# Attention denominators inverted on GpSimd by a power and one Newton step instead of on VectorE

## The chip, the core and the metric

The kernel runs on one core of a Trainium2 chip. The metric is the time of one execution on the device in microseconds (us), the median of three runs. A core has five engines that work through streams of their own and meet at semaphores: TensorE (PE in the profile, its weight loads PEld), VectorE (DVE), ScalarE (ACT), GpSimd (POOL) and SyncE (SP, which issues DMAs).

## The reference, cut to what matters

The program is a decoder of two layers: attention, a linear cross attention, a feed-forward with low-rank parts, a state-space block, a second attention over a context, and a routed feed-forward, each with a residual sum and a layer norm. The change touches the two softmax attentions:

```python
scores = jnp.einsum('bhqd,bhkd->bhqk', q, k) / jnp.sqrt(jnp.float32(D_K))
attn = jax.nn.softmax(scores, axis=-1)
out = jnp.einsum('bhqk,bhkd->bhqd', attn, v)
out = out.transpose(0, 2, 1, 3).reshape(B, S, HIDDEN)
return jnp.einsum('bse,oe->bso', out, w_o)
...
scores = jnp.einsum('bhqdm,bhkdm->bhqkm', qh, kh) / math.sqrt(dk)
weights = jax.nn.softmax(scores, axis=3)
out = jnp.einsum('bhqkm,bhkdm->bhqdm', weights, vh)
out = jnp.transpose(out, (0, 2, 1, 3, 4)).reshape(b, s, dm)
return out @ Wo.T + bo
```

The batch is 8, a sequence 128 tokens, the width 512; the first attention has 32 heads of 16, the second 16 heads of 8 with 4 members each.

## The kernel before, in words

`attention0` and `attention1` are built alike. Each takes the batch in four pairs of sequences. `run` is a hardware loop of three turns and a last turn written out behind it. In a turn, `attend` works through NU score tiles of 128x512 (16 in the first attention, 32 in the second), and then the next pair is brought in (`enter`) and projected to its keys, queries and values (`project`). Only then the output projection of the present pair follows, in two halves. In the last turn there is no next pair, so the output projection comes right behind the products.

One score tile goes round the engines: TensorE multiplies (`scores`), VectorE takes the row maximum and subtracts it (peak, shifted), ScalarE takes the exponential (probs), TensorE transposes it (`turn`), ScalarE copies the transpose out of PSUM (probsT), and TensorE multiplies it with the values and with a matrix of ones (`values`). Sums and denominators so land side by side in one PSUM bank: columns 0 to 255 are the sums, 256 to 511 the denominators. There are two such banks (`ring_o`), and the output of a pair is made in four quarters, q = 0 to 3, one bank each.

A quarter is finished by three engines. ScalarE copies the sums to SBUF (`copy_sums`, lines 418 and 1876), waiting until the quarter two before is done (o_lo). VectorE inverts the denominators from PSUM into the same tile (`invert`, lines 481 and 1979), which also frees the bank; it does so between its score tiles, the third quarter ahead of `enter`, the fourth behind it. GpSimd (`divide_and_split`) multiplies sums and inverted denominators (lines 343 and 1791), rounds the result to the type that the matmul takes (oh, lines 348 and 1796) and subtracts to get the rest (ol, lines 351 and 1799, which counts up o_lo). The output projection waits for o_lo of the second quarter before its first half, and of the fourth before its second.

The order on each engine is that of the code; nothing else schedules it. The functions named `low`, `high` and `split_products` keep each operand in two parts of fewer bits, three matmuls for one product (line 226). In the last turn of the second attention VectorE runs the factors of the norm and then `skip`, which counts up the ring of score banks that the output projection takes its own banks from.

Of the kernel before, what the change touches and what calls it, by code (L numbers as in the profile page):

```python
# [13 lines left out]
P = 128  # L14
# [17 lines left out]
def nth(turn, per, k, given=0):  # L32

    return turn * per + k + 1 + given
# [43 lines left out]
def carry(eng):  # L78

    eng.nop(nofuse=True)  # L80
# [150 lines left out]
def constants(nc, c):  # L231

    def sb(name, shape, dt=F32):
        return c.enter_context(nc.sbuf_tensor(name, shape, dt))

    t = dict(
        ident=sb("ident", [P, P]), ones=sb("ones", [P, P]),
        head0=sb("head0", [P, 4]), member1=sb("member1", [P, 4]), group16=sb("group16", [P, 8]),
        group4=sb("group4", [P, 32]), block16=sb("block16", [P, P]), causal=sb("causal", [P, P]),
    )  # L240
    made = c.enter_context(nc.semaphore("constants_made"))
    masks = c.enter_context(nc.semaphore("masks_made"))
    ident, ones = t["ident"], t["ones"]
    with nc.Block() as block:

        @block.gpsimd
        def _(pool):
            nc.gpsimd.memset(ident[:, :], 0.0).then_inc(made, 1)
            nc.gpsimd.memset(ones[:, :], 1.0).then_inc(made, 1)
            pool.wait_ge(made, 2)  # L250

            nc.gpsimd.affine_select(out=ident[:, :], in_=ident[:, :], compare_op=ALU.not_equal, fill=1.0,
                                    base=0, pattern=[[-1, P]], channel_multiplier=1).then_inc(made, 1)
            nc.gpsimd.affine_select(out=t["causal"][:, :], in_=ones[:, :], compare_op=ALU.is_ge, fill=0.0,
                                    base=0, pattern=[[1, P]], channel_multiplier=-1).then_inc(made, 1)

        @block.vector
        def _(dve):
            dve.wait_ge(made, 4)


            nc.vector.tensor_reduce(t["head0"][:, :], ident[:, :].rearrange("p (h j d) -> p j h d", j=4, d=16),
                                    axis=AX.XY, op=ALU.add).then_inc(masks, 1)
            nc.vector.tensor_reduce(t["member1"][:, :], ident[:, :].rearrange("p (a m) -> p m a", m=4),
                                    axis=AX.X, op=ALU.add).then_inc(masks, 1)
            nc.vector.tensor_reduce(t["group16"][:, :], ident[:, :].rearrange("p (g d) -> p g d", d=16),
                                    axis=AX.X, op=ALU.add).then_inc(masks, 1)
            nc.vector.tensor_reduce(t["group4"][:, :], ident[:, :].rearrange("p (g d) -> p g d", d=4),
                                    axis=AX.X, op=ALU.add).then_inc(masks, 1)
            dve.wait_ge(masks, 4)  # L270
            nc.vector.tensor_copy(t["block16"][:, :].rearrange("p (g d) -> p g d", d=16),
                                  t["group16"][:, :].unsqueeze(2).to_broadcast([P, 8, 16])).then_inc(masks, 1)
            dve.wait_ge(masks, 5)
    return t


def attention0(nc, c, t, res, norm, x, w_attn, later):
# [5 lines left out]
    with ExitStack() as s:  # L283
# [3 lines left out]
        def sem(name):  # L287
            return c.enter_context(nc.semaphore("a_" + name))
# [27 lines left out]
        ring_s = Ring(banks[0:4], sem("s_filled"), sem("s_freed"), list(range(NU)) + pair("x", "out"),  # L316
                      list(range(SPARE)) + pair("x"))
        ring_o = Ring(banks[6:8], pv_done, sem("o_freed"), range(4))
        divided, copied, o_lo = sem("divided"), sem("copied"), sem("o_lo")
        STEPS = 2  # L320
        PRODUCTS, LAG, DEEP, GIVEN = NU // 2, 2, 4, 4
        ring_a = Ring(banks[4:6], sem("a_filled"), sem("a_freed"), list(range(NU)) + pair("k", "q", "v"),
                      pair("k", "q", "v"))
# [10 lines left out]
        def divide_and_split(pool, it, q):  # L334

            j, part = q // 2, slice(2 * (q % 2), 2 * (q % 2) + 2)
            toks = slice(j * P, (j + 1) * P)
            pool.wait_ge(ring_o.freed, nth(it, 4, q, 2))
            pool.wait_ge(o_lo, nth(it, 4, q - 1, 2))
            carry(pool)  # L340
            den = sums[:, q % 2, 2 * P:]
            carry(pool)
            nc.gpsimd.tensor_tensor(attn[:, :], sums[:, q % 2, 0:2 * P], den, ALU.mult).then_inc(divided, 1)
            pool.wait_ge(divided, nth(it, 4 * STEPS, STEPS * q + STEPS - 2))
            pool.wait_ge(ring_s.filled, nth(it, len(ring_s.uses), out_at + j, len(ring_s.first) - len(ring_s.uses)))
            carry(pool)
            src = attn[:, :].rearrange("p (e n) -> p e n", e=2)
            nc.gpsimd.tensor_copy(oh[:, part, toks], src).then_inc(divided, 1)
            pool.wait_ge(divided, nth(it, 4 * STEPS, STEPS * q + STEPS - 1))
            carry(pool)  # L350
            nc.gpsimd.tensor_tensor(ol[:, part, toks], src, oh[:, part, toks].bitcast(F32), ALU.subtract).then_inc(o_lo, 1)

        with nc.Block() as block:
# [31 lines left out]
            @block.scalar  # L385
            def _(act):
                act.sem_inc(ring_a.freed, 2)

                def high(dst, bank, j, done):
                    nc.scalar.activation(dst[:, :, j * P:(j + 1) * P], bank[:, :].rearrange("p (k n) -> p k n", k=KT),  # L390
# [22 lines left out]
                def attend(it, enter_next, project_next):  # L413
                    def copy_sums(q):
                        act.wait_ge(pv_done, nth(it, PRODUCTS, PRODUCTS // 4 * (q + 1) - 1, GIVEN))
                        act.wait_ge(o_lo, nth(it, 4, q - 2, 2))
                        carry(act)
                        nc.scalar.activation(sums[:, q % 2, 0:2 * P], ring_o.tiles[q % 2][:, 0:2 * P], ACT.Copy).then_inc(copied, 1)

                    for i in range(NU + 2):  # L420
                        if i >= 2:
# [22 lines left out]
            @block.vector  # L444
            def _(dve):
                dve.sem_inc(ring_s.freed, 4 + SPARE)
                dve.sem_inc(ring_o.freed, 2)
                dve.sem_inc(pv_done, GIVEN)
                dve.sem_inc(o_lo, 2)
                dve.sem_inc(probs_ready, 2)  # L450
# [24 lines left out]
                def attend(it, enter_next, project_next):  # L475
                    link = Chain(dve, chain, LINKS, it)

                    def invert(q):
                        dve.wait_ge(copied, nth(it, 4, q))
                        carry(dve)  # L480
                        nc.vector.reciprocal(sums[:, q % 2, 2 * P:], ring_o.tiles[q % 2][:, 2 * P:]).then_inc(ring_o.freed, 1)

                    for i in range(NU):
                        if isinstance(it, int) and 2 <= i < 2 * PAIRS:

# [6 lines left out]
                        nc.vector.tensor_tensor(shifted[:, i % 2].rearrange("p (h k) -> p h k", h=4), sc,  # L492
                                                peak[:, i % 2].unsqueeze(2).to_broadcast([P, 4, P]), ALU.subtract)\
                            .then_inc(ring_s.freed, 1)
                        if i % 4 == 2 and i >= 10:
                            invert(i // 4 - 2)
                    invert(2)
                    enter_next()
                    invert(3)
                    if isinstance(it, int):  # L500
                        norm.factors(dve, 0, EARLY)
                    project_next()
# [1211 lines left out]
def attention1(nc, c, t, res, norm, ctx, w_qkv, w_oT, b_o, small, later):  # L1714
# [5 lines left out]
    with ExitStack() as s:  # L1720
        def sb(name, shape, dt=F32):
            return s.enter_context(nc.sbuf_tensor("c_" + name, shape, dt))

        def sem(name):
            return c.enter_context(nc.semaphore("c_" + name))
# [38 lines left out]
        ring_s = Ring(banks[0:4], sem("s_filled"), sem("s_freed"), list(range(NU)) + pair("x", "c", "v", "out"),  # L1764
                      list(range(SPARE)) + pair("x", "c", "v"))
        ring_o = Ring(banks[6:8], pv_done, sem("o_freed"), range(4))
        divided, copied, o_lo = sem("divided"), sem("copied"), sem("o_lo")
        STEPS = 2
        PRODUCTS, LAG, DEEP, GIVEN = NU // 2, 3, 8, 4
        ring_a = Ring(banks[4:6], sem("a_filled"), sem("a_freed"), list(range(NU)) + pair("k", "q"), pair("k", "q"))  # L1770
        FOLDS = 3 * KT
# [10 lines left out]
        def divide_and_split(pool, it, q):  # L1782
# [4 lines left out]
            pool.wait_ge(o_lo, nth(it, 4, q - 1, 2))  # L1787
            carry(pool)
            den = sums[:, q % 2, 2 * P:]
            carry(pool)  # L1790
            nc.gpsimd.tensor_tensor(attn, sums[:, q % 2, 0:2 * P], den, ALU.mult).then_inc(divided, 1)  # L1791
            pool.wait_ge(divided, nth(it, 4 * STEPS, STEPS * q + STEPS - 2))
            pool.wait_ge(ring_s.filled, nth(it, len(ring_s.uses), out_at + j, len(ring_s.first) - len(ring_s.uses)))
            carry(pool)
# [6 lines left out]
        with nc.Block() as block:  # L1801
# [42 lines left out]
            def _(act):  # L1844
# [26 lines left out]
                def attend(it, enter_next, project_next):  # L1871
                    def copy_sums(q):
                        act.wait_ge(pv_done, nth(it, PRODUCTS, PRODUCTS // 4 * (q + 1) - 1, GIVEN))
                        act.wait_ge(o_lo, nth(it, 4, q - 2, 2))
                        carry(act)
                        nc.scalar.activation(sums[:, q % 2, 0:2 * P], ring_o.tiles[q % 2][:, 0:2 * P], ACT.Copy).then_inc(copied, 1)

                    for i in range(NU + 2):
                        if i >= 2:
# [30 lines left out]
                act.wait_ge(w_in[3], 16)  # L1910
                nc.scalar.activation(wh["o"][:, :, :], raw[3], ACT.Copy).then_inc(w_hi, 1)
                act.sem_inc(ring_a.freed, 2)
                act.wait_ge(fold_freed, FOLDS + 2)
                act.wait_ge(set_up, 4)

# [3 lines left out]
            @block.vector  # L1919
            def _(dve):  # L1920
                dve.sem_inc(ring_s.freed, 4 + SPARE)
                dve.sem_inc(ring_o.freed, 2)
                dve.sem_inc(pv_done, GIVEN)
                dve.sem_inc(o_lo, 2)
                dve.sem_inc(probs_ready, 2)
# [47 lines left out]
                def attend(it, enter_next, project_next):  # L1973
                    link = Chain(dve, chain, LINKS, it)

                    def invert(q):
                        dve.wait_ge(copied, nth(it, 4, q))
                        carry(dve)
                        nc.vector.reciprocal(sums[:, q % 2, 2 * P:], ring_o.tiles[q % 2][:, 2 * P:]).then_inc(ring_o.freed, 1)  # L1979

                    for i in range(NU):
                        if isinstance(it, int) and 2 <= i < 2 * PAIRS:

# [8 lines left out]
                            .then_inc(ring_s.freed, 1)  # L1992
                        if i == NU // 2 and not isinstance(it, int):
                            normalize(it, it + 1)
                        if i % 8 == 0 and i >= 16:
                            invert(i // 8 - 2)
                    invert(2)
                    enter_next()
                    invert(3)
                    if isinstance(it, int):  # L2000
                        norm.factors(dve, 0, EARLY)
                    project_next()
# [455 lines left out]
```

## Time and profile before

| | |
|---|---|
| median of 3 runs | 2254.44 us (2253.81 to 2255.13) |
| the profiled execution, its own time | 2253.87 us |
| its span, first to last instruction | 2252.1 us |
| TensorE busy | 2104.8 us, 93% |
| VectorE busy | 1624.4 us, 72% |
| ScalarE busy | 1179.2 us, 52% |
| GpSimd busy | 932.1 us, 41% |
| first attention | about 0 to 243 us of the span |
| second attention | about 1835 to 2184 us |

Busy time of TensorE counts overlapping matmuls and is not the same as the engine at its peak. The rows of a timeline give the start, the duration, the engine and line, what is written from what, and in brackets how long the engine sat idle before it and who ended that wait. An instruction's successor can start a little before its shown end.

### The profile page before, as it was taken

What the parts mean: (1) busy time and instruction counts of PE and PEld (TensorE: products, weight loads), DVE (VectorE), ACT (ScalarE), POOL (GpSimd) and SP (SyncE); (2) the same over time, 40 slices, a digit from 0 to 9 for tenths busy, and PEclk for the clock granted to TensorE, in tenths of its full rate; (3) what the DMA queues carried; (4) which work ended last, traced back from release to release, by engine and by line L of the source; (5) the groups of instructions that cost most, each with busy time, mean ns of one, the idle gap of its engine ahead of it and who ended that gap; (6) DMA issues with size and microseconds to landing.
All of it is one profiled execution on the core that took longest, in us unless ns stands there. A gap on an engine that the chain in (4) does not pass through costs nothing. (4 is left out here: it accounts for less than half of the span.)

```text
span 2252.1 us, 43171 instructions
## 1 busy us (share of the span) xinstructions
PE 2104.8 (93%) x14464; PEld 1647.7 (73%) x14464; DVE 1624.4 (72%) x2392; ACT 1179.2 (52%) x1714; POOL 932.1 (41%) x675
## 2 busy tenths in 40 slices
PE   7998787999999999999999999999999879999977
PEld 5666665778878877878877877877887665775656
DVE  5666767886687687588588588588578558668678
ACT  4444413674575475376376277367356236566541
POOL 0111022583485386188188178168348200011021
PEclk9999988999999999999999999999999889999988
DMA  3000202111011011011011011011001020010000
GB/s 131 10 19 1 62 1 71 51 56 38 29 58 38 15 57 52 14 53 57 0 57 67 0 44 58 23 43 58 14 30 39 1 99 2 11 44 2 1 1 38
DMA packets 39445, 81.35 MB, mean 36 GB/s; under 512 B 8712, under 2 KB 10376, under 8 KB 39368
## 3 DMA queue, kind: packets, MB, share of 16 engines
q1 hardware_dynamic: 39288, 80.01, 10.6%
q8 instruction: 54, 0.88, 0.2%
q0 software_dynamic: 80, 0.26, 0.1%
q14 instruction: 23, 0.19, 0.0%
HBM read 77.37 MB, written 2.88 MB: 36 GB/s over the span
## 5 line engine op out<-in xcount | busy, mean ns | idle before, releaser
L1374 DVE SCALAR_TENSOR_TENSOR m_conv<-m_x,m_par,m_conv 128x508 f32<-128x508 f32 (+2 forms) x384 | 283.8, 739 | 25.6 <-ACT m_conv L1242 3.6
L1461 DVE TENSOR_TENSOR m_decay<-m_decay,m_cb 128x1024 f32<-128x1024 f32 x128 | 226.3, 1768 | 70.1 <-ACT m_decay L1318 70.1
L1213 POOL TENSOR_TENSOR m_yg<-m_yg,m_gate 128x512 f32 (+1 forms) x126 | 218.0, 1730 | 124.6 <-ACT m_gate L1330 109.8
L226 PE MATMUL m_x<-m_x_high,m_wih 128*128 128x512 f32 x512 | 221.0, 432 | 4.4 <-DVE m_conv L1374 4.4
L1498 DVE TENSOR_TENSOR m_ygl<-m_yg,m_ygh 128x512 fp32r<-128x512 f32 x128 | 88.6, 692 | 171.6 <-ACT m_ygh L1235 170.8
L1318 ACT ACTIVATE m_decay<-m_decay 128x1024 f32<-128x1024 f32 x128 | 136.0, 1062 | 143.0 <-DVE m_decay L1470 141.8
L1185 POOL TENSOR_TENSOR m_wil<-m_raw_in,m_wih 128x1024 fp32r<-128x1024 f32 x64 | 206.4, 3226 | 0.0
L1235 ACT ACTIVATE m_ygh<-m_yg 128x512 fp32r<-128x512 f32 x128 | 80.5, 629 | 240.3 <-PE m_y L226 233.7
L226 PE MATMUL m_y<-m_woh,m_ygh 128*128 128x512 f32 x512 | 203.0, 397 | 2.1 <-DVE m_ygl L1498 1.4
L226 PE MATMUL m_x<-m_x_high,m_wil 128*128 128x512 f32 x512 | 201.7, 394 | 0.0
L226 PE MATMUL m_y<-m_wol,m_ygh 128*128 128x512 f32 x512 | 200.5, 392 | 0.0
L226 PE MATMUL m_y<-m_woh,m_ygl 128*128 128x512 f32 x512 | 200.4, 391 | 0.0
L226 PE MATMUL m_x<-m_x_low,m_wih 128*128 128x512 f32 x512 | 200.2, 391 | 0.0
L226 PE MATMUL m_g<-m_x_high,m_wih 128*128 128x512 f32 x512 | 199.2, 389 | 0.0
L226 PE MATMUL m_g<-m_x_low,m_wih 128*128 128x512 f32 x512 | 199.2, 389 | 0.0
L226 PE MATMUL m_g<-m_x_high,m_wil 128*128 128x512 f32 x512 | 199.1, 389 | 0.0
L1221 POOL TENSOR_TENSOR m_squares<-m_squares,m_gate 128x512 f32<-128x512 f32 x128 | 166.0, 1297 | 12.0 <-DVE m_gate L1492 2.1
L1470 DVE TENSOR_SCALAR m_decay<-m_d 128x1024 f32<-128x1024 f32 x128 | 155.7, 1217 | 5.5 <-DVE m_cb L1386 5.5
L1185 POOL TENSOR_TENSOR m_ygl<-m_raw_bc,m_ygh 128x512 fp32r<-128x512 f32 x16 | 20.2, 1283 | 316.3 <-ACT m_ygh L1235 316.3
L1216 POOL TENSOR_TENSOR m_gate<-m_yg 128x512 f32 (+1 forms) x126 | 131.3, 1042 | 21.3 <-POOL m_yg L1213 13.2
L1791 POOL TENSOR_TENSOR c_mixer<-c_sums 128x256 f32<-128x256 f32 x16 | 11.8, 739 | 297.4 <-DVE c_sums L1979 297.4
L1662 PE MATMUL m_y<-m_decay,m_xdt 128*64 128x128 f32 x2048 | 127.6, 278 | 4.5 <-DVE m_decay L1461 4.5
(378 smaller groups left out, 5219.7 us busy)
## 6 DMA issues: line engine op xcount, KB each, us to landing
m_raw_in<-in_w_chunks SPq DMA_DIRECT2D x64, 512.0 KB, 3.3
m_raw_out<-in_w_out SPq DMA_DIRECT2D x64, 256.0 KB, 3.4
a_raw<-in_w_attn SPq DMA_DIRECT2D x4, 1024.0 KB, 9.8
m_raw_bc<-in_w_bc SPq DMA_DIRECT2D x8, 512.0 KB, 4.0
a_xin<-in_x SPq DMA_DIRECT2D x4, 512.0 KB, 3.9
res<-in_x SPq DMA_DIRECT2D x1, 2048.0 KB, 17.3
l_cin<-in_ctx SPq DMA_DIRECT2D x8, 256.0 KB, 2.7
m_diff_s<-cs_parts SPq DMA_DIRECT2D x128, 6.0 KB
```

The lines of the kernel that those rows point to most:

```text
L226: ins = nc.tensor.matmul(out, a, b, start=first and k == 0 and m == 0, stop=last and k == n - 1 and m == 2)
L1185: nc.gpsimd.tensor_tensor(dst, src, high_part.bitcast(F32), ALU.subtract).then_inc(done, 1)
L1213: nc.gpsimd.tensor_tensor(y, y, gate[:, i, half], ALU.mult).then_inc(gated, 1)
L1216: nc.gpsimd.tensor_tensor(gate[:, i, half], y, y, ALU.mult).then_inc(squared, 1)
L1221: nc.gpsimd.tensor_tensor(sums, sums, gate[:, i, half], ALU.add).then_inc(summed, 1)
L1235: nc.scalar.activation(dst, src, ACT.Copy, scale=scale).then_inc(done, 1)
L1318: nc.scalar.activation(decay[:, half], decay[:, half], ACT.Exp).then_inc(decayed, 1)
L1374: ins = nc.vector.scalar_tensor_tensor(out=acc[:, :, d:], in0=bank[:, :, :P - d], scalar=taps(TAPS - 1 - d), in1=acc[:, :, d:], op0=ALU.mu ...
L1461: nc.vector.tensor_tensor(decay[:, half], decay[:, half], cb[:, 4 * half:4 * half + 4, :].rearrange("p b l -> p (b l)").unsqueeze(1) .to_b ...
L1470: nc.vector.tensor_scalar(decay[:, half].rearrange("p h n -> p (h n)"), bank[:, :], 0.0, None, ALU.min).then_inc(ring_d.freed, 1)
L1498: nc.vector.tensor_tensor(ygl[m][:, :, :], yg[:, 4 * m:4 * m + 4, b * P:(b + 1) * P], ygh[m][:, :, :].bitcast(F32), ALU.subtract).then_inc ...
L1662: ins = nc.tensor.matmul(bank[h * HD:(h + 1) * HD, cols], xdt[:, half, b, h * HD:(h + 1) * HD], decay[:, half, h, cols], start=True, stop= ...
```

## The change

The reciprocals leave VectorE. ScalarE's copy takes the whole bank, sums and denominators, and frees the bank. GpSimd then raises the denominators to the power of -1 (against a tile that holds -1 in one column, repeated along the row), and refines it by a Newton step, r(2 - d r), in three instructions, ahead of the multiply, the rounding and the rest. Each instruction waits for the one before it. In the second attention the same lines change in the same way.

```diff
             nc.gpsimd.memset(ones[:, :], 1.0).then_inc(made, 1)
-            pool.wait_ge(made, 2)
+            nc.gpsimd.memset(t["minus_one"][:, :], -1.0).then_inc(made, 1)
+            pool.wait_ge(made, 3)
...
             den = sums[:, q % 2, 2 * P:]
+            nc.gpsimd.tensor_tensor(attn[:, :], den, t["minus_one"][:, :].to_broadcast([P, 2 * P]), ALU.pow).then_inc(divided, 1)
+            pool.wait_ge(divided, nth(it, 4 * STEPS, STEPS * q))
             carry(pool)
-            nc.gpsimd.tensor_tensor(attn[:, :], sums[:, q % 2, 0:2 * P], den, ALU.mult).then_inc(divided, 1)
+            nc.gpsimd.tensor_tensor(den, den, attn[:, :], ALU.mult).then_inc(divided, 1)
+            pool.wait_ge(divided, nth(it, 4 * STEPS, STEPS * q + 1))
+            carry(pool)
+            nc.gpsimd.tensor_scalar(den, den, -1.0, 2.0, ALU.mult, ALU.add).then_inc(divided, 1)
+            pool.wait_ge(divided, nth(it, 4 * STEPS, STEPS * q + 2))
+            carry(pool)
+            nc.gpsimd.tensor_tensor(attn[:, :], attn[:, :], den, ALU.mult).then_inc(divided, 1)
+            pool.wait_ge(divided, nth(it, 4 * STEPS, STEPS * q + 3))
+            carry(pool)
+            nc.gpsimd.tensor_tensor(attn[:, :], sums[:, q % 2, 0:2 * P], attn[:, :], ALU.mult).then_inc(divided, 1)
...
-                        nc.scalar.activation(sums[:, q % 2, 0:2 * P], ring_o.tiles[q % 2][:, 0:2 * P], ACT.Copy).then_inc(copied, 1)
+                        nc.scalar.activation(sums[:, q % 2], ring_o.tiles[q % 2][:, :], ACT.Copy).then_inc(ring_o.freed, 1)
...
-                    def invert(q):
-                        dve.wait_ge(copied, nth(it, 4, q))
-                        carry(dve)
-                        nc.vector.reciprocal(sums[:, q % 2, 2 * P:], ring_o.tiles[q % 2][:, 2 * P:]).then_inc(ring_o.freed, 1)
...
-                        if i % 4 == 2 and i >= 10:
-                            invert(i // 4 - 2)
-                    invert(2)
                     enter_next()
-                    invert(3)
```

On GpSimd, one quarter of the first attention (a_sums holds sums and denominators, a_attn the quotient) stands so before:

```order
L343 TENSOR_TENSOR a_attn<-a_sums 128x256 [waits a_o_freed,a_o_lo]
L348 CAST a_oh<-a_attn 128x2x128 [waits a_divided,a_s_filled]
L351 TENSOR_TENSOR a_ol<-a_attn,a_oh 128x2x128 [waits a_divided]
L343 TENSOR_TENSOR a_attn<-a_sums 128x256 [waits a_o_freed,a_o_lo]
L348 CAST a_oh<-a_attn 128x2x128 [waits a_divided,a_s_filled]
```

And so in the changed kernel, where L343 is now the power:

```order
L343 TENSOR_TENSOR a_attn<-a_sums,minus_one 128x256 [waits a_o_freed,a_o_lo]
L346 TENSOR_TENSOR a_sums<-a_sums,a_attn 128x256 [waits a_divided]
L349 TENSOR_SCALAR a_sums<-a_sums 128x256 [waits a_divided]
L352 TENSOR_TENSOR a_attn<-a_attn,a_sums 128x256 [waits a_divided]
L355 TENSOR_TENSOR a_attn<-a_sums,a_attn 128x256 [waits a_divided]
L360 CAST a_oh<-a_attn 128x2x128 [waits a_divided,a_s_filled]
L363 TENSOR_TENSOR a_ol<-a_attn,a_oh 128x2x128 [waits a_divided]
```

Three instructions of a quarter have become seven, one behind the other.

On VectorE, between the score tiles of the first attention, the first reciprocal stands so before:

```order
L490 TENSOR_REDUCE a_peak<-a_bank 128x4
L161 REGISTER_ALU
L492 TENSOR_TENSOR a_shifted<-a_bank,a_peak 128x512
L479 ISA
L481 RECIPROCAL a_sums<-a_bank 128x256
L65 REGISTER_ALU
L490 TENSOR_REDUCE a_peak<-a_bank 128x4
```

And at the same place in the changed kernel:

```order
L497 TENSOR_REDUCE a_peak<-a_bank 128x4
L161 REGISTER_ALU
L499 TENSOR_TENSOR a_shifted<-a_bank,a_peak 128x512
L65 REGISTER_ALU
L497 TENSOR_REDUCE a_peak<-a_bank 128x4
```

The reciprocal and the wait ahead of it are gone; the tiles follow one another.

## Rows read from the trace of the kernel before

**Rows 1.** Busy time in stretches of one loop turn, first and second attention.

```profile
core 0: us, PE busy (x) PEld busy (x) DVE busy (x) ACT busy (x) POOL busy (x), PEclk, DMA share, GB/s
92.00:146.00 54.00, 49.34 (x504) 36.72 (x502) 32.62 (x44) 24.35 (x44) 7.44 (x12) 1.00 0.06 20
2030.00:2111.00 81.00, 77.04 (x868) 53.71 (x868) 58.56 (x84) 49.79 (x92) 9.94 (x14) 1.00 0.01 1
```

**Rows 2.** Timeline of VectorE and ScalarE, one turn of the first attention.

```profile
start us, us, engine line op out<-in xcount [idle before <-releaser]
108.21 1.75 DVE L481 RECIPROCAL a_sums<-a_bank 128x256 f32<-128x256 f32 x1
...
119.65 1.76 DVE L481 RECIPROCAL a_sums<-a_bank 128x256 f32<-128x256 f32 x1 [1.52 <-ACT a_sums L418]
...
105.62 0.37 ACT L418 ACTIVATE a_sums<-a_bank 128x256 f32<-128x256 f32 x1
```

**Rows 3.** Timeline of TensorE, the same turn: its waits, and the output projection's start.

```profile
111.94 0.65 PE L532 MATMUL a_bank<-ident,a_probs 128*128 128x128 f32 x4 [0.25 <-ACT a_probs L428]
...
116.99 0.43 PE L591 MATMUL a_bank<-a_probsT,a_va 128*32 128x128 f32 x8 [0.35 <-DVE a_sums L481]
...
118.84 0.66 PE L532 MATMUL a_bank<-ident,a_probs 128*128 128x128 f32 x4 [0.77 <-ACT a_probs L428]
...
122.68 0.38 PE L226 MATMUL a_bank<-a_xh,a_wh_k 128*128 128x256 f32 x1 [1.30 <-DVE a_xl L459]
...
139.76 0.39 PE L226 MATMUL a_bank<-a_wh_o,a_oh 128*128 128x512 f32 x1
```

**Rows 4.** Groups of instructions by line, first attention (45 to 245 us).

```profile
line engine op names shapes xcount | busy us, mean ns | idle before us <-releasers
L481 DVE RECIPROCAL a_sums<-a_bank 128x256 f32<-128x256 f32 x16 | 28.0, 1751 | 6.6 <-ACT a_sums L418 6.6
L343 POOL TENSOR_TENSOR a_attn<-a_sums 128x256 f32<-128x256 f32 x16 | 11.7, 731 | 196.5 <-DVE a_sums L481 196.4
L348 POOL CAST a_oh<-a_attn 128x256 fp32r<-128x256 f32 x16 | 6.4, 398 | 2.5 <-POOL a_attn L343 2.5
L401 ACT ACTIVATE a_kT<-a_bank 128x512 f32<-128x512 f32 x6 | 3.6, 597 | 18.5 <-PE a_bank L226 18.5
```

**Rows 5.** Timelines of ScalarE, GpSimd and TensorE, last turn of the first attention.

```profile
217.10 0.37 ACT L418 ACTIVATE a_sums<-a_bank 128x256 f32<-128x256 f32 x1
...
234.78 0.73 POOL L343 TENSOR_TENSOR a_attn<-a_sums 128x256 f32<-128x256 f32 x1
235.67 0.40 POOL L348 CAST a_oh<-a_attn 128x256 fp32r<-128x256 f32 x1 [0.16 <-POOL a_attn L343]
236.21 0.72 POOL L351 TENSOR_TENSOR a_ol<-a_attn,a_oh 128x256 fp32r<-128x256 f32 x1
...
236.99 0.50 PE L226 MATMUL a_bank<-a_wh_o,a_oh 128*128 128x512 f32 x1 [1.79 <-POOL a_ol L351]
...
241.21 0.40 PE L226 MATMUL a_bank<-a_wh_o,a_ol 128*128 128x512 f32 x1
```

**Rows 6.** Timeline of TensorE, a turn of the second attention: two of its waits.

```profile
1979.80 0.65 PE L2054 MATMUL c_bank<-ident,c_work 128*128 128x128 f32 x4 [1.16 <-ACT c_work L1886]
...
1993.11 0.66 PE L2054 MATMUL c_bank<-ident,c_work 128*128 128x128 f32 x4 [0.25 <-ACT c_work L1886]
```

**Rows 7.** Last turn of the second attention: ScalarE, TensorE, and TensorE's granted clock.

```profile
2162.68 0.37 ACT L1876 ACTIVATE c_sums<-c_bank 128x256 f32<-128x256 f32 x1
...
2174.35 0.77 PE L226 MATMUL c_bank<-c_wh_o,c_oh 128*128 128x512 f32 x1 [6.56 <-DVEq L2043]
...
2179.61 0.51 PE L226 MATMUL c_bank<-c_wh_o,c_oh 128*128 128x512 f32 x1
...
2182.28 0.40 PE L226 MATMUL c_bank<-c_wh_o,c_ol 128*128 128x512 f32 x1
...
core 0: us, PE busy (x), PEclk, DMA share, GB/s
2174.40:2179.40 5.00, 5.00 (x12) 0.50 0.02 5
```

**Rows 8.** Two-input passes of 512 columns by line, GpSimd and VectorE.

```profile
L1831 POOL TENSOR_TENSOR res<-c_xin,c_bias_o 128x512 f32 x6 | 7.5, 1281 | 0.0
L492 DVE TENSOR_TENSOR a_shifted<-a_bank,a_peak 128x512 f32<-128x512 f32 x58 | 40.1, 692 | 2.0
```

**Rows 9.** One group of the norm's rsqrt on VectorE, by line.

```profile
L172 DVE SCALAR_TENSOR_TENSOR norm_rstd<-norm_n,norm_rstd 128x6 f32<-128x6 f32 x3 | 0.5, 166 | 0.1
```

More of the change, by code:

```diff
@@ L238, in constants @@
         head0=sb("head0", [P, 4]), member1=sb("member1", [P, 4]), group16=sb("group16", [P, 8]),
-        group4=sb("group4", [P, 32]), block16=sb("block16", [P, P]), causal=sb("causal", [P, P]),
+        group4=sb("group4", [P, 32]), block16=sb("block16", [P, P]), causal=sb("causal", [P, P]), minus_one=sb("minus_one", [P, 1]),
     )
@@ L258, in _ @@
         def _(dve):
-            dve.wait_ge(made, 4)
+            dve.wait_ge(made, 5)
             nc.vector.tensor_reduce(t["head0"][:, :], ident[:, :].rearrange("p (h j d) -> p j h d", j=4, d=16),
@@ L318, in attention0 @@
         ring_o = Ring(banks[6:8], pv_done, sem("o_freed"), range(4))
-        divided, copied, o_lo = sem("divided"), sem("copied"), sem("o_lo")
-        STEPS = 2
+        divided, o_lo = sem("divided"), sem("o_lo")
+        STEPS = 6
         PRODUCTS, LAG, DEEP, GIVEN = NU // 2, 2, 4, 4
@@ L387, in _ @@
                 act.sem_inc(ring_a.freed, 2)
+                act.sem_inc(ring_o.freed, 2)
                 def high(dst, bank, j, done):
@@ L446, in _ @@
                 dve.sem_inc(ring_s.freed, 4 + SPARE)
-                dve.sem_inc(ring_o.freed, 2)
                 dve.sem_inc(pv_done, GIVEN)
@@ L1766, in attention1 @@
         ring_o = Ring(banks[6:8], pv_done, sem("o_freed"), range(4))
-        divided, copied, o_lo = sem("divided"), sem("copied"), sem("o_lo")
-        STEPS = 2
+        divided, o_lo = sem("divided"), sem("o_lo")
+        STEPS = 6
         PRODUCTS, LAG, DEEP, GIVEN = NU // 2, 3, 8, 4
@@ L1789, in divide_and_split @@
             den = sums[:, q % 2, 2 * P:]
+            nc.gpsimd.tensor_tensor(attn, den, t["minus_one"][:, :].to_broadcast([P, 2 * P]), ALU.pow).then_inc(divided, 1)
+            pool.wait_ge(divided, nth(it, 4 * STEPS, STEPS * q))
             carry(pool)
-            nc.gpsimd.tensor_tensor(attn, sums[:, q % 2, 0:2 * P], den, ALU.mult).then_inc(divided, 1)
+            nc.gpsimd.tensor_tensor(den, den, attn, ALU.mult).then_inc(divided, 1)
+            pool.wait_ge(divided, nth(it, 4 * STEPS, STEPS * q + 1))
+            carry(pool)
+            nc.gpsimd.tensor_scalar(den, den, -1.0, 2.0, ALU.mult, ALU.add).then_inc(divided, 1)
+            pool.wait_ge(divided, nth(it, 4 * STEPS, STEPS * q + 2))
+            carry(pool)
+            nc.gpsimd.tensor_tensor(attn, attn, den, ALU.mult).then_inc(divided, 1)
+            pool.wait_ge(divided, nth(it, 4 * STEPS, STEPS * q + 3))
+            carry(pool)
+            nc.gpsimd.tensor_tensor(attn, sums[:, q % 2, 0:2 * P], attn, ALU.mult).then_inc(divided, 1)
             pool.wait_ge(divided, nth(it, 4 * STEPS, STEPS * q + STEPS - 2))
@@ L1875, in copy_sums @@
                         carry(act)
-                        nc.scalar.activation(sums[:, q % 2, 0:2 * P], ring_o.tiles[q % 2][:, 0:2 * P], ACT.Copy).then_inc(copied, 1)
+                        nc.scalar.activation(sums[:, q % 2], ring_o.tiles[q % 2][:, :], ACT.Copy).then_inc(ring_o.freed, 1)
                     for i in range(NU + 2):
@@ L1912, in _ @@
                 act.sem_inc(ring_a.freed, 2)
+                act.sem_inc(ring_o.freed, 2)
                 act.wait_ge(fold_freed, FOLDS + 2)
@@ L1921, in _ @@
                 dve.sem_inc(ring_s.freed, 4 + SPARE)
-                dve.sem_inc(ring_o.freed, 2)
                 dve.sem_inc(pv_done, GIVEN)
@@ L1974, in attend @@
                     link = Chain(dve, chain, LINKS, it)
[L1976 to L1979, printed above, removed]
                     for i in range(NU):
@@ L1994, in attend @@
                             normalize(it, it + 1)
-                        if i % 8 == 0 and i >= 16:
-                            invert(i // 8 - 2)
-                    invert(2)
                     enter_next()
-                    invert(3)
                     if isinstance(it, int):
```

## The prediction

> **What bounds the kernel now.** Only the two attentions are touched, so I read them stretch by stretch. In one loop turn of the first attention TensorE is busy 49.34 us of 54 and VectorE 32.62, and in one of the second 77.04 of 81 and 58.56; GpSimd works 7.44 and 9.94 us [rows 1]. TensorE sets the pace, so the 32 reciprocals of 1.751 us [rows 4], 56 us in all, are not 56 us to win. Next I looked at TensorE's idle gaps in one turn [rows 3] and laid VectorE's reciprocals beside them [rows 2]. After the one at 108.21 TensorE waits 0.25 us for ScalarE's exponentials, which waited for VectorE. At 116.99 it waits 0.35 for the bank that a reciprocal frees; at 118.84, 0.77, behind another; and at 122.68, 1.30 for a_xl, which stood behind the reciprocal of 119.65. That is 2.67 us of 54. Last I followed the two places where nothing follows the attention: in the last turn there is no next pair to project, so the output projection waits for GpSimd (236.99 in the first attention [rows 5]) and, in the second, for VectorE (6.56 us before 2174.35 [rows 7]).
>
> **What goes: VectorE's reciprocals.** Of the 2.67 us, the 0.25, the 0.35 less about 0.1, and the 0.77 go. Of the 1.30 about 0.6 stays: the last transposed exponentials and the two xh copies on ScalarE, 0.60 us each [rows 4], and then a_xl, still come one behind the other. I take 2.0 us a turn; the bounds are 0, if another wait takes the place of each, and 2.67. Three turns have a projection behind them and keep this: **-6.0 us**. In the second attention a reciprocal and a normalisation in the same place cost TensorE 1.16, the next reciprocal 0.25 [rows 6]; the third I count as nothing. 1.4 us a turn, three turns: **-4.2 us**, bounds 0 and -4.9.
>
> **What is moved to ScalarE.** The copy goes from 128x256, 0.37 us [rows 5], to 128x512; a copy of that shape takes 0.60 [rows 4]. That is 0.23 us, 32 times, on an engine with idle time in each pair of score tiles; I cost it at nothing inside the turns, since TensorE's row of work covers it, and it counts once in each chain below. If the cover were gone it would cost 7 us. The freeing of the bank moves with the copy, so the bank comes free earlier than behind the reciprocal.
>
> **What is added on GpSimd.** For each of the 32 quarters: a power, a multiply, a tensor_scalar, a multiply, ahead of the three old instructions. Now the old ones take 0.89 from the first start to the second, 0.54 to the third, and 0.72: 2.15 us [rows 5]. A multiply of this shape is 0.731, a one-input pass (the cast) 0.398 [rows 4], and each step waits about 0.16 for the one before. The three Newton instructions are 0.89 + 0.55 + 0.89 = 2.33, the gap behind the power 0.16. With X for the power, a quarter takes T = X + 2.33 + 0.16 + 2.15 = X + 4.64 us, and the next starts 0.14 later.
>
> X is in no row. From below: it reads two inputs and writes one, as the multiply of 0.731 does; nothing excludes even the cast's 0.398, but the sum hardly changes there, as copies then set the chain. From above: the kernel has one power made of plain instructions, the rsqrt of the normalisations, 12 of them (three rows of three like L172, and three single ones [rows 9]); 12 passes of 0.731 are 8.8 us. The nearest row is the same work on the other engine: VectorE inverts 256 columns in 1.751. On a two-input pass of 512 columns GpSimd takes 1281 ns and VectorE 692 [rows 8], a ratio of 1.85; 1.85 x 1.751 gives **X = 3.24**, T = 7.88. This is an estimate and the weakest step here.
>
> The rows show 1.85 for that ratio. The Trainium skill, GPSIMD Engine Reference, § 4.1 Engine selection and § 3.1, advises VectorE for elementwise work and states 1.96 for a two-input add; by that figure X would be 3.43 and the sum below 1.1 us higher.
>
> **Where the longer quarter is hidden, and where not.** In a turn of the first attention the first copy starts at 105.62 [rows 2]; with 0.60 for it and 0.17 to GpSimd, the first power starts at 106.4. The second half of the output projection starts about 2.8 us behind 139.76 [rows 3], less 2.0: 140.5. Four quarters one behind the other and three gaps of 0.14 need 4T + 0.42; they fit into 34.1 us while T is under 8.4, X under 3.8. At 3.24 they fit, covered by the next pair's projection. ScalarE's third and fourth copies also wait for the quarters two before, in front of its other work; at T = 7.88 the second quarter is done at about 122.3, before the projection wants its first copy. Nothing else is queued behind GpSimd in the loop but the second attention's two bias adds of 1.281 [rows 8], which have 80 us turns.
>
> In the **last turn of the first attention** there is no cover. The copy at 217.10 [rows 5] ends at 217.70, the power starts at 217.87, and the fourth quarter ends at 217.87 + 4 x 7.88 + 0.42 = 249.81, where now it ends at 236.93: +12.9. The 12 matmuls behind it now run from 236.99 to 241.61 (4.62 us) [rows 5]. After 6.56 us without work 12 such matmuls took 5.26, at a granted clock of 0.50, which is the lower level, 1.2 GHz [rows 7]; this wait is about 14 us, so I add 0.6. **+13.5**.
>
> In the **last turn of the second attention** VectorE now holds TensorE until 2174.35, since its reciprocal and the factors of the norm stand ahead of the step that frees the ring. With no reciprocal the factors are done earlier, and the first half of the projection follows the products directly. The second half waits for GpSimd: the third copy at 2162.68, some 0.5 earlier by two gaps like the 0.25 of [rows 6], ends at 2162.78, and two quarters from 2162.95 end at 2162.95 + 2 x 7.88 + 0.14 = 2178.85. With 5.26 us at the lower clock the projection ends at 2184.2; now it ends at 2182.7 [rows 7]. **+1.5**.
>
> The sum: -6.0 - 4.2 + 13.5 + 1.5 = **+4.8 us**, so 2258.7 for the profiled execution of 2253.87, and 2259.2 against the median of 2254.44. Each us of X adds 4 in one tail and 2 in the other, 6 in all; beyond X = 3.8 the three turns of the first attention add 12 more, 18 per us.
>
> **The rivals.** *Fast power.* If X is near the multiply's 0.73, T is 5.37. In the first tail the second copy then sets the chain: it ends about 240.8, +3.9, and 0.3 for the clock. In the second, 2162.95 + 10.74 + 0.14 = 2173.8, and the projection ends at 2179.1: -3.6. With the turns, -6.0 + 4.2 - 4.2 - 3.6 = -9.6: 2244.8. The side changes where the sum is zero, X = 3.24 - 4.8/6 = 2.4. For it speaks that GpSimd's passes are bound by moving operands (0.398 with one input, 0.731 with two); against it, that no single multiply inverts anything and that VectorE's own inversion is far longer than its other passes. *No change that can be told:* a run of this kernel tells about 0.2%, 4.5 us, from nothing, so X from 1.7 to 3.2 ends there, about 2252. *Long power.* At X = 8.8, T is 13.44 and GpSimd becomes the bound of the first attention. Four quarters need 54.2 us from 106.4, so the projection starts at 160.6 instead of 140.5: 3 x (20.1 - 2.0) = +54. The tails: 217.87 + 54.2 = 272.0, +35.7 with the clock, and 2162.95 + 27.0 = 2190.0, +12.7. With -4.2: +98, 2353, and more if the second attention's turns wait too. Here it would be a fall into another regime. For it: the rsqrt's 12 instructions show what a power takes when it is worked out step by step. The Trainium skill, GPSIMD Engine Reference, § 7 Performance pitfalls, states 4 cycles per element for a dependent fp32 chain; 12 such steps over 256 columns would be an estimated 10.2 us, no row here shows it, and by it the time would be some 25 us beyond 2353. *The reciprocals were covered:* if the turns give nothing back, the sum is +15, 2269; the matching gaps [rows 2, 3] speak against it.
>
> **How the numbers follow.** I take X below 1.7 with 0.27, from 1.7 to 3.2 with 0.24, and above 3.2 with 0.49, of which 0.17 is beyond 7.3. Faster by over 0.2%: 0.27; within: 0.24; slower: 0.49. The likeliest is the forecast, X = 3.24 and a little slower, 2259. The low end is the fast power, 2244. The high end leaves out the 0.17: at X = 7.3 the sum is 4.8 + 0.54 x 6 + 3.5 x 18 = +71, 2325.
>
> **What would show it.** The power's row on GpSimd gives X at once. The first attention's turn should take about 52 us from one output projection to the next, with the 0.77 gone; the last GpSimd write of that attention should come at 249.8 less the 6.0 gained before it, 243.8; in the second, TensorE's 6.56 us gap should move from before the first half of the last projection to before its second half and be about 9. If the power is far from 3.24, the forecast misses by 6 us per us below 3.8 and by 18 above. If it is near and the time still is off, the turns are wrong.

## The result, and the profile after

The changed kernel takes 3420.78 us (median of 4 runs, 3419.69 to 3421.64); the kernel before, run beside it, 2254.12. The ratio is 1.518 [1.5163, 1.5197]. The forecast was 2259.2 with a range up to 2325: the sign was right, the size was not.

The page of the changed kernel, its first two parts: busy time and share of each engine, and the span in 40 slices.

```profile
span 3418.6 us, 43388 instructions
...
PE 2155.2 (63%) x14464; PEld 1688.7 (49%) x14464; DVE 1570.7 (46%) x2360; ACT 1187.5 (35%) x1714; POOL 2308.3 (68%) x804
...
PE   5322142300779999999999999998872431633306
...
POOL 4979979799128374756556564737069699696992
PEclk8656566655889999999999999998986665866657
```

VectorE has 32 instructions fewer and 53.7 us less to do (1624.4 before), as the change says. GpSimd went from 932.1 us to 2308.3. The two attentions now fill about a quarter of the span each, up to 858 and from 2444 to 3350 us: there GpSimd's digits are 6 to 9 from its first power on, and TensorE's mostly 0 to 4. The stretch between the attentions is as long as before to within 1 us.

The page's costliest groups (count, busy us, mean ns of one, idle time before them and what ended it) name the instruction:

```profile
L1793 POOL TENSOR_TENSOR c_mixer<-c_sums,minus_one 128x256 f32<-128x256 f32 x16 | 659.4, 41210 | 158.0 <-ACT c_sums L1890 156.8
L343 POOL TENSOR_TENSOR a_attn<-a_sums,minus_one 128x256 f32<-128x256 f32 x16 | 658.0, 41124 | 114.8 <-ACT a_sums L431 112.9
```

One power takes 41.12 us in the first attention and 41.21 in the second, where the multiply that stood on this line took 0.731 [rows 4]. The 32 of them are 1317 us, and the time grew by 1167.

The timeline of GpSimd in the first turn of the first attention (start, duration, instruction, idle before it) shows one quarter whole, the start of the next, and the start of the next turn:

```profile
52.30 41.16 POOL L343 TENSOR_TENSOR a_attn<-a_sums,minus_one 128x256 f32<-128x256 f32 x1 [46.50 <-ACT a_sums L431]
93.60 0.72 POOL L346 TENSOR_TENSOR a_sums<-a_sums,a_attn 128x256 f32<-128x256 f32 x1
94.50 0.41 POOL L349 TENSOR_SCALAR a_sums<-a_sums 128x256 f32<-128x256 f32 x1 [0.17 <-POOL a_sums L346]
95.05 0.72 POOL L352 TENSOR_TENSOR a_attn<-a_attn,a_sums 128x256 f32<-128x256 f32 x1
95.92 0.72 POOL L355 TENSOR_TENSOR a_attn<-a_sums,a_attn 128x256 f32<-128x256 f32 x1
96.81 0.40 POOL L360 CAST a_oh<-a_attn 128x256 fp32r<-128x256 f32 x1 [0.17 <-POOL a_attn L355]
97.36 0.72 POOL L363 TENSOR_TENSOR a_ol<-a_attn,a_oh 128x256 fp32r<-128x256 f32 x1
98.21 41.13 POOL L343 TENSOR_TENSOR a_attn<-a_sums,minus_one 128x256 f32<-128x256 f32 x1
...
257.17 41.12 POOL L343 TENSOR_TENSOR a_attn<-a_sums,minus_one 128x256 f32<-128x256 f32 x1 [21.16 <-ACT a_sums L431]
```

The six instructions behind the power take what the sum gave them: 4.64 was forecast from the power's end to the last write, and 98.08 - 93.46 is 4.62. A quarter comes every 45.91 us. The turn is 257.17 - 52.30 = 204.87 us: four quarters, and 21.2 us in which GpSimd waits for the first copy of the next turn.

Who waits shows in the waits of the first attention's stretch (waiter, whom it waited for, total us, times, longest):

```profile
PE a_bank L226 <- POOL a_ol L363: 311.1, 4, 87.3
...
ACT a_sums L431 <- POOL a_ol L363: 281.0, 7, 44.8
...
POOL a_attn L343 <- ACT a_sums L431: 112.9, 4, 46.5
```

TensorE's output projection waits for GpSimd once in each of the four turns. ScalarE's copies wait too, in front of its other work: the one at 98.17 has waited 35.00 us, and transposed exponentials start on ScalarE right behind it. GpSimd has its 21 us of idle time in spite of being the bound: the second half of the projection waits for the fourth quarter, the next turn's products stand behind it on TensorE, and the first copy needs those. The timelines of TensorE and ScalarE show where that stretch begins and ends:

```profile
236.14 0.79 PE L226 MATMUL a_bank<-a_wh_o,a_oh 128*128 128x512 f32 x1 [74.89 <-POOL a_ol L363]
...
256.43 0.58 ACT L431 ACTIVATE a_sums<-a_bank 128x512 f32<-128x512 f32 x1
```

It takes 20.3 us; before, the same stretch took 17.7 (142.48 to 160.13). In the windows view of that turn (busy time of each engine, then the granted TensorE clock, DMA share, GB/s) TensorE is busy for little more than a quarter of the stretch:

```profile
52.30:257.17 204.87, 57.15 (x508) 42.74 (x504) 26.60 (x40) 25.10 (x45) 179.32 (x28) 0.63 0.01 3
```

[rows 1] had 49.34 busy of 54 and a clock of 1.00 there. In the last turns the projections wait 87 us each, in place of 1.79 [rows 5] and 6.56 [rows 7], as TensorE's timeline tells:

```profile
852.58 0.79 PE L226 MATMUL a_bank<-a_wh_o,a_oh 128*128 128x512 f32 x1 [87.28 <-POOL a_ol L363]
...
3344.03 0.80 PE L226 MATMUL c_bank<-c_wh_o,c_oh 128*128 128x512 f32 x1 [87.17 <-POOL c_ol L1813]
```

The growth can be counted. VectorE's last addition to res in the first attention begins at 857.24; before it was 241.64: +615.6. The first transpose of the block behind the second attention begins at 3351.98, before at 2185.88: +1166.1 in all, which is the whole difference. So +550.5 lies behind the first attention, all but 1 us of it in the second. The windows of a turn and of the last turn there, from one addition to res to the next:

```profile
2700.69:2918.04 217.35, 85.44 (x866) 0.68 0.04 12
...
3133.82:3348.82 215.00, 63.68 (x728) 0.64 0.00 1
```

Before, they took 80.61 and 72.77.

### The profile page after: what moved, and what is told of

Read it like the earlier page. It is cut to its first block and busy times, and to the rows that moved or that the text cites. A ratio compares the mean times of both kernels' runs of the same rounds, so it can differ in the third digit from the quotient of the medians.

```text
span 3418.6 us, 43388 instructions
## 1 busy us (share of the span) xinstructions
PE 2155.2 (63%) x14464; PEld 1688.7 (49%) x14464; DVE 1570.7 (46%) x2360; ACT 1187.5 (35%) x1714; POOL 2308.3 (68%) x804
## 5 line engine op out<-in xcount | busy, mean ns | idle before, releaser
L1793 POOL TENSOR_TENSOR c_mixer<-c_sums,minus_one 128x256 f32<-128x256 f32 x16 | 659.4, 41210 | 158.0 <-ACT c_sums L1890 156.8
L343 POOL TENSOR_TENSOR a_attn<-a_sums,minus_one 128x256 f32<-128x256 f32 x16 | 658.0, 41124 | 114.8 <-ACT a_sums L431 112.9
L226 PE MATMUL c_bank<-c_wh_o,c_oh 128*128 128x512 f32 x32 | 17.1, 536 | 355.4 <-POOL c_ol L1813 316.7
L226 PE MATMUL a_bank<-a_wh_o,a_oh 128*128 128x512 f32 x32 | 17.4, 545 | 353.9 <-POOL a_ol L363 311.1
L226 PEld LDWEIGHTS c_bank<-c_wh_o,c_oh 128*128 128x128 f32 x32 | 8.3, 259 | 359.4 <-POOL c_ol L1813 318.4
## 6 DMA issues: line engine op xcount, KB each, us to landing
res<-in_x SPq DMA_DIRECT2D x1, 2048.0 KB, 17.7
```

Of the source, the lines that this page charges most:

```text
L226: ins = nc.tensor.matmul(out, a, b, start=first and k == 0 and m == 0, stop=last and k == n - 1 and m == 2)
L343: nc.gpsimd.tensor_tensor(attn[:, :], den, t["minus_one"][:, :].to_broadcast([P, 2 * P]), ALU.pow).then_inc(divided, 1)
L1793: nc.gpsimd.tensor_tensor(attn, den, t["minus_one"][:, :].to_broadcast([P, 2 * P]), ALU.pow).then_inc(divided, 1)
```

## The experiments

The theory after this profile (A): the sum is right and only the power's duration X was wrong. Rivals: the reciprocals on VectorE were covered anyway (B); the freeing of the bank by the copy is what the turns gain, not the missing reciprocals; and, on the power itself, whether its 41 us depend on the values, the exponent or the shape (C and its rivals).

**The power replaced by one multiply.** Its operands stay the same, and the denominators are then not inverted; this is the forecast's fast power.

```
- nc.gpsimd.tensor_tensor(attn[:, :], den, t["minus_one"][:, :].to_broadcast([P, 2 * P]), ALU.pow)
+ nc.gpsimd.tensor_tensor(attn[:, :], den, t["minus_one"][:, :].to_broadcast([P, 2 * P]), ALU.mult)
```

> The changed kernel with the power replaced by a multiply of the same operands, so the denominators are not inverted; everything else stays, all seven GpSimd instructions of a quarter too. Theory A (the power's own 41.1 us is the whole loss, and the other terms of the prediction hold): this is the prediction's case of a fast power, X = 0.72, 2244.8 us, 9.6 below before: three turns of each attention give back 2.0 and 1.4 us, the first attention's tail costs 4, the second's gains 3.6. Theory B (seven instructions with their waits, or the wider copies on ScalarE, cost by themselves and the reciprocals were covered): 2254 or more.

2245.43 us, 0.997 [0.9959, 0.998] of the kernel before, which took 2252.05 beside it: 6.6 us faster. In the lines view the instruction is 0.61 us. Then come windows from one addition to res to the next (TensorE's busy time, granted clock): a turn and the last turn of each attention in the kernel before, and the same here, with one turn more; and TensorE's timeline of a turn and of both tails, as the last turns are called here:

```profile
L343 POOL TENSOR_TENSOR a_attn<-a_sums,minus_one 128x256 f32<-128x256 f32 x16 | 9.8, 613 | 142.9 <-ACT a_sums L431 141.4 <-issue 0.5
```

```profile
91.01:145.52 54.51, 49.85 (x506) 1.00 0.05 19
200.04:241.64 41.60, 34.21 (x376) 0.96 0.00 1
2029.34:2109.95 80.61, 76.65 (x866) 1.00 0.01 1
2109.95:2182.72 72.77, 62.09 (x728) 0.93 0.01 2
```

```profile
88.66:142.50 53.84, 51.25 (x506) 0.97 0.05 19
142.50:194.78 52.28, 49.67 (x506) 1.00 0.00 0
194.78:239.96 45.18, 36.14 (x376) 0.86 0.01 1
2026.10:2105.33 79.23, 76.67 (x866) 1.00 0.01 1
2105.33:2173.48 68.15, 59.87 (x728) 0.97 0.01 2
```

```profile
119.67 0.38 PE L226 MATMUL a_bank<-a_xh,a_wh_k 128*128 128x256 f32 x1 [0.69 <-DVE a_xl L471]
...
234.44 0.79 PE L226 MATMUL a_bank<-a_wh_o,a_oh 128*128 128x512 f32 x1 [6.03 <-POOL a_ol L363]
...
2163.67 0.47 PE L226 MATMUL c_bank<-c_wh_o,c_oh 128*128 128x512 f32 x1 [1.13 <-DVEq L2048]
...
2168.83 0.56 PE L226 MATMUL c_bank<-c_wh_o,c_oh 128*128 128x512 f32 x1 [2.12 <-POOL c_ol L1813]
```

B falls. Of the four waits of [rows 3] one is left, 0.69 where 1.30 stood. The turn at full clock is 52.28, against 54.51 before: 2.23 gained, 2.0 forecast. A turn of the second attention is 79.23 against 80.61: 1.38, 1.4 forecast. The first tail has its longer wait for GpSimd (6.03 for 1.79) and is 3.6 us longer, 4.2 forecast; in the second the wait moves from VectorE to GpSimd, and it is 4.6 us shorter, 3.6 forecast. So with a fast power each kind of term comes out near the sum; the total, 6.6, falls short of the 9.6 forecast, which is just outside the interval (4.5 to 9.2). The two profiled executions lie 8.9 apart (2245.01 and 2253.87), so part of the shortfall is a difference from one execution to the next. Two things in the trace are not in the sum: one turn at a clock of 0.97 is 1.6 us longer, and the first turn of the second attention gives nothing back (121.65 us from the first matmul to the first addition to res, 121.46 before), where the sum had three turns with 1.4 each. Why that turn gains nothing is not shown.

**Four multiplies in the power's place**, so an X of 4 x 0.61 + 3 x 0.15 = 2.9 us, near the estimate.

```
- nc.gpsimd.tensor_tensor(attn[:, :], den, minus_one, ALU.pow)
+ nc.gpsimd.tensor_tensor(attn[:, :], den, minus_one, ALU.mult)
...
```

(four times the added line, each waiting for the one before it, with the operands written short here)

> The same with four multiplies one behind the other in place of the power, so that the place of the power takes 4 x 0.72 + 3 x 0.16 = 3.4 us, about the 3.24 that the prediction took; denominators are not inverted. Theory A: the prediction's sum at X = 3.4, 4.8 + 0.16 x 6 = 5.8 above before, 2260 us, the turns still 2.0 and 1.4 shorter and all of the loss in the two last turns. Theory B: no turn shorter, about 2270.

2257.39 us, 1.0023 [1.0013, 1.0034]: slower by 5.3, with an interval of 2.9 to 7.7. With X = 2.9 the sum gives 4.8 - 6 x 0.34 = +2.8, just below the interval. Between this kernel and the one above lie 12 us for 2.3 us of X, 5.2 per us; the forecast's slope was 6. In TensorE's timeline the waits of both tails grew, and the windows give the tails' length:

```profile
241.48 0.80 PE L226 MATMUL a_bank<-a_wh_o,a_oh 128*128 128x512 f32 x1 [10.89 <-POOL a_ol L372]
...
2179.29 0.80 PE L226 MATMUL c_bank<-c_wh_o,c_oh 128*128 128x512 f32 x1 [6.68 <-POOL c_ol L1831]
```

```profile
192.99:247.01 54.02, 36.56 (x376) 0.84 0.00 1
2111.29:2183.73 72.44, 59.66 (x728) 0.95 0.01 2
```

The turns stay as short as with one multiply (52.27 and 79.07). The first tail is 8.8 us longer than with one multiply and the second 4.3: 3.9 and 1.9 per us of X, where the forecast had 4 and 2.

**Newton's step taken out**, the power kept: is GpSimd the bound in all of both attentions, tails and turns?

```
- nc.gpsimd.tensor_tensor(den, den, attn[:, :], ALU.mult)
- nc.gpsimd.tensor_scalar(den, den, -1.0, 2.0, ALU.mult, ALU.add)
- nc.gpsimd.tensor_tensor(attn[:, :], attn[:, :], den, ALU.mult)
```

> The changed kernel without the three instructions of the Newton step; the power stays. Theory A (GpSimd is the bound of both attentions at this power, every quarter's work stands end to end): a quarter is 2.33 us shorter, 32 quarters give 75 us, 3346 us. Theory B (the loss is in waits of the other engines for each other, and the length of a quarter beside the power does not count): 3420, no change.

3344.08 us (2 runs), 1.4851 [1.4821, 1.4881]: 76.7 less than the changed kernel. Every quarter's 2.33 us came back, 32 times (74.6). So all 32 quarters lie on the path, those of the second attention too: about 33 us for one us of a quarter, where the forecast had 18.

**Seven powers ahead of everything**, with the multiply in the attentions, to measure the power by itself. Its own time (2464.99 us, one run) holds the seven powers and says nothing of the kernel; the timeline does.

```
+ nc.gpsimd.tensor_tensor(t["power"][:, 0:64], t["base"][:, 0:64], t["minus_one"][:, :].to_broadcast([P, 64]), ALU.pow)
...
+ nc.gpsimd.tensor_tensor(t["power"][:, 0:256], t["base"][:, 0:256], t["full"][:, :], ALU.pow)
```

> The kernel of e1 (no inversion) with seven powers ahead of the first attention, for their rows alone: 256, 128 and 64 columns; 256 columns of 8 partitions; 256 columns with a full tile of exponents instead of one repeated column; exponent 0.5; base 1. Theory C (a fixed number of steps for each column, all partitions of a core at once): 41, 20.6, 10.3 us; 41 for 8 partitions; 41 for the full tile, for 0.5 and half of it for 128 columns of ones. Theory D (the elements of a column one after the other): 8 partitions take half of 41 or less. Theory E (start-up cost): 64 columns take over 30. Theory F (the repeated column or the values make it slow): the full tile, or exponent 0.5, or base 1 is shorter.

GpSimd's timeline (power is the result; base holds 3.0, ones 1.0, half 0.5, full a whole tile of -1):

```profile
2.59 41.16 POOL L264 TENSOR_TENSOR power<-base,minus_one 128x256 f32<-128x256 f32 x1
43.83 20.73 POOL L266 TENSOR_TENSOR power<-base,minus_one 128x128 f32<-128x128 f32 x1
64.63 10.52 POOL L268 TENSOR_TENSOR power<-base,minus_one 128x64 f32<-128x64 f32 x1
75.22 41.10 POOL L270 TENSOR_TENSOR power<-base,minus_one 8x256 f32<-8x256 f32 x1
116.41 41.23 POOL L272 TENSOR_TENSOR power<-base,full 128x256 f32<-128x256 f32 x1
157.71 41.12 POOL L274 TENSOR_TENSOR power<-base,half 128x256 f32<-128x256 f32 x1
198.91 20.71 POOL L276 TENSOR_TENSOR power<-ones,minus_one 128x128 f32<-128x128 f32 x1
```

The power costs (41.16 - 10.52) / 192 = 0.160 us a column and about 0.3 us beside. 8 partitions take as long as 128; a square root as long as an inversion; a base of 1 as long as 3; a full tile of exponents as long as one repeated column. Of these, only the number of columns moved it. What GpSimd does in that time no run here tells.

**The copy alone.** From the kernel before: ScalarE copies sums and denominators and frees the bank, VectorE inverts at its old places, now from the copy, and GpSimd waits for that.

```
- nc.scalar.activation(sums[:, q % 2, 0:2 * P], ring_o.tiles[q % 2][:, 0:2 * P], ACT.Copy).then_inc(copied, 1)
+ nc.scalar.activation(sums[:, q % 2], ring_o.tiles[q % 2][:, :], ACT.Copy).then_inc(ring_o.freed, 1)
...
- nc.vector.reciprocal(sums[:, q % 2, 2 * P:], ring_o.tiles[q % 2][:, 2 * P:]).then_inc(ring_o.freed, 1)
+ nc.vector.reciprocal(sums[:, q % 2, 2 * P:], sums[:, q % 2, 2 * P:]).then_inc(copied, 1)
```

> The kernel before with one part of the change alone: ScalarE copies the whole bank, sums and denominators, and frees it; VectorE inverts in SBUF at the old places, GpSimd multiplies as before. Theory A (the wider copies are covered, the gain of the fast power came from VectorE's reciprocals leaving their places): the 0.35 us waits for the bank go, no more than 1 us a turn of the first attention, 2251 to 2254 us. Theory B (the gain came from freeing the bank earlier): most of the 7 us that the multiply in place of the power gained, 2247 or less.

2254.85 us, 1.0005 [0.9996, 1.0014] of 2253.6: no difference. TensorE's waits in a turn (timeline):

```profile
112.56 0.66 PE L532 MATMUL a_bank<-ident,a_probs 128*128 128x128 f32 x4 [0.25 <-ACT a_probs L429]
...
119.45 0.66 PE L532 MATMUL a_bank<-ident,a_probs 128*128 128x128 f32 x4 [1.16 <-ACT a_probs L429]
...
123.50 0.38 PE L226 MATMUL a_bank<-a_xh,a_wh_k 128*128 128x256 f32 x1 [1.50 <-DVE a_xl L459]
```

The 0.35 that [rows 3] shows behind the bank is gone, and 1.16 and 1.50 stand where 0.77 and 1.30 stood. What the multiply's turns gain comes from the reciprocals that have left, not from the bank that is free earlier.

**The step ahead of the last reciprocal.** From the kernel before: in the last turn of each attention, which has no next pair, the step that frees the ring stands ahead of the last reciprocal and of the norm's factors.

```
                     enter_next()
+                    if isinstance(it, int):
+                        project_next()
                     invert(3)
                     if isinstance(it, int):
                         norm.factors(dve, 0, EARLY)
-                    project_next()
+                    else:
+                        project_next()
```

> The kernel before with one step of VectorE moved: in the last turn of each attention the count-up of the score ring stands ahead of the fourth reciprocal and of the norm's factors, not behind them. Theory A (as the prediction read the tail: VectorE's order holds TensorE for 6.56 us in the second attention): the first half of the last projection starts at 2167.5 instead of 2174.4, the second waits for GpSimd's 2172.5, and all ends some 6 us earlier: 2246 to 2249 us. Theory B (the wait is for GpSimd's quarters): no change, 2252 to 2254.

2248.37 us, 0.9979 [0.997, 0.9988]: 5.2 us faster between the medians (2.7 to 6.8 by the interval), without anything on GpSimd. In TensorE's timeline of the second attention's last turn the 6.56 us of [rows 7] are gone, and a shorter wait is left behind GpSimd; that turn takes 65.71 us in place of 72.77, and the last one of the first attention 40.03 in place of 41.60:

```profile
2163.84 0.50 PE L226 MATMUL c_bank<-c_wh_o,c_oh 128*128 128x512 f32 x1
...
2168.68 0.50 PE L226 MATMUL c_bank<-c_wh_o,c_oh 128*128 128x512 f32 x1 [1.78 <-POOL c_ol L1802]
```

**Both, and the reciprocals moved.** VectorE keeps its reciprocals, but behind the entry into the next pair: the two edits above, one reciprocal at i == 10 (20 in the second attention), the other three behind enter_next and the moved step.

```
-                        if i % 4 == 2 and i >= 10:
-                            invert(i // 4 - 2)
-                    invert(2)
+                        if i == 10:
+                            invert(0)
                     enter_next()
...
-                    invert(3)
+                    for q in range(1, 4):
+                        invert(q)
```

> Both, and the reciprocals kept on VectorE but moved: the first stays between the score tiles (in the second attention four tiles later, away from the normalisation), the second to fourth come behind the next pair's entry. Theory A: the sum of what the traces show, 6 us from the ring, 0.35 + 0.77 + 0.6 in each of three turns of the first attention, about 1.2 in each of the second, 2238 to 2242 us, below the fast power's 2245 without a power. Theory B (the reciprocals' cost only moves to the projection or to the copies on ScalarE): no better than the ring alone, 2246 to 2249.

2240.06 us, 0.9945 [0.9933, 0.9956] of 2253.6: 13.5 us faster between the medians (9.9 to 15.1 by the interval), where a power as cheap as a multiply gave 6.6. In the timeline of a turn two of TensorE's four waits of [rows 3] are left; the window is that turn's:

```profile
108.19 0.66 PE L535 MATMUL a_bank<-ident,a_probs 128*128 128x128 f32 x4 [0.24 <-ACT a_probs L429]
...
117.09 0.38 PE L226 MATMUL a_bank<-a_xh,a_wh_k 128*128 128x256 f32 x1 [0.69 <-DVE a_xl L459]
...
87.27:139.92 52.65, 49.79 (x506) 1.00 0.06 20
```

So the moved reciprocals give most of what the missing ones gave: a turn is 52.65 where the multiply's kernel has 52.28, and one of the second attention 79.37 where that has 79.23. What puts this kernel ahead are the last turns, 40.30 and 66.31 us in place of 45.18 and 68.15.

## Why the prediction was wrong

**The step that failed** is the power's duration X: "1.85 x 1.751 gives X = 3.24", and with it the bound "12 passes of 0.731 are 8.8 us". Measured: 41.12, 13 times the estimate and 4.7 times what was called the upper end. Neither row was a bound on it. That VectorE inverts in 1.751 tells what its inversion costs, and the 1.85 is a ratio of passes that add or subtract; the 12 instructions of the rsqrt tell how a power can be built from short passes on VectorE, and not how long GpSimd takes for one inside an instruction. The Trainium skill, GPSIMD Engine Reference, § 7 Performance pitfalls, with its 4 cycles per element for a dependent chain and the forecast's count of 12 steps, gave an estimate of 10.2 us. The measurement is four times that and decides. Whether the cycles or the count are off, no run here tells. The chance of 0.17 beyond X = 7.3 was the only place left for the truth, and the longest time worked out there from rows was 2353.

**A second step failed behind it: the slope.** The forecast had "beyond X = 3.8 the three turns of the first attention add 12 more, 18 per us"; at X = 41.12 its own lines give +680 of the measured 1167, so that the right X alone would have led to about 2934 us. The run without Newton's step measures about 33 per us. What the lines had and what they left out shows attention by attention.

In the **first attention** they held. T = X + 4.64 plus a gap of 0.14 is 45.90 at X = 41.12; the trace has 45.91. The lines (start at 106.4, four quarters and three gaps, against 140.5, less 2.0) give +147.4 for each of three turns and +165.0 for the last, 607 in all; measured +150.8, +149.9, +150.1 and +164.8, together +615.6. Of the 3 us that a turn is beyond the lines, 2.6 are the second half of its projection: after the wait of 74.89 us its 12 matmuls ran at a granted clock of 0.50, the lower level (1.2 GHz), and took 5.4 us, where they took 2.8 before. So the fall into another regime was described rightly there and entered far deeper.

In the **second attention** they left out most. Its turns were put down as "more if the second attention's turns wait too", with no size. They do: the first is 135 us longer, and the next two take 217.35 and 215.78 in place of 80.61. The last turn grew by 142, where the lines give 77: they let two quarters follow the third copy, but at this X four quarters stand one behind the other, from the first copy at 3159.95 on, and the third copy itself waits until 3206.50.

**The turns' gains held** with the multiply in the power's place: -2.0 was 2.23, and -1.4 was 1.38 in two turns of the second attention and nothing in the third. At X = 0.61 the kernel is faster by 6.6, at 2.9 slower by 5.3; a straight line between them is zero at 1.9, where the sum put the turn of the sign at 2.4.

**The tails held in kind** at a small X: in the first the chain of four quarters, in the second the wait that moves from VectorE to GpSimd. The run with the moved step confirms its reading of [rows 7]: the 6.56 us came from the order of VectorE's instructions, and 5.2 us came back by moving that one step, in the last turns of both attentions.

**The rival that the reciprocals were covered** fell with the multiply; *fast power*, as a condition, gave 2245.43 where 2244.8 was worked out, though from a kernel before that stood 2.4 us lower on that chip.

## What to carry to other kernels

An operation that no row shows has no upper bound from its neighbours: where the whole forecast hangs on it, keep a wide tail, and measure it first, alone, at the shape in question. Replacing it by one multiply and by four separated its price from everything else in two runs. And ask whether the stall is the work itself or its place in the queue: here the reciprocals could stay on VectorE. Moving them and one step of the last turn gave 13.5 us, 5.2 of which came by that step alone; taking them away at the price of a multiply gave 6.6.

## What the runs showed of the hardware

GpSimd's power takes 0.160 us a column and about 0.3 us beside (10.52, 20.73 and 41.16 us for 64, 128 and 256 columns), the same for 8 partitions as for 128, for an exponent of 0.5 as for -1, and for a base of 1 as for 3. Its multiply with one repeated column took 0.61 us where one with two full operands of the same shape took 0.73. After its long waits TensorE starts low: in the changed kernel the granted clock was 0.63 on average over a turn of the first attention, and after 87.28 us of waiting the projection's matmuls took 0.63 us each, at a granted clock of 0.50 (the lower level, 1.2 GHz), before they came down to 0.40 at 1.00 (2.4 GHz).
